# A graph network on one core: results in place, loads five groups ahead, and one-hot and window copies exchanged between VectorE and GpSimd in the node-spreading stages

### What does this kernel compute?

```python
# layer 2: add the attention sums of the edges, then normalise
x = x + segment_sum(xt[row] * alpha, col)
h = relu(layernorm(x))
# layer 3: a SAGE convolution, used twice
def _sage_conv(x, edge_index, W_l, b_l, W_r):
    agg = segment_sum(x[src], dst) / max(deg, 1)
    return agg @ W_l.T + b_l + x @ W_r.T
h = relu(_sage_conv(h, edge_index, W1_l, b1, W1_r))
x = x + _sage_conv(h, edge_index, W2_l, b2, W2_r)
```

### What does the change do?

In `spread_nodes`, for all three calls: the loaded rows get a ring of 12, the result is written over them and stored from there (the tensors `xo` and `sum` go); row loads are issued five groups ahead of the queue's other work; places are loaded for four groups at a time into a ring of 2; the one-hot is made by VectorE; all window copies are made by GpSimd; ScalarE normalises a group before it takes the next group's deviation.

```diff
-        IN = 4
+        IN, WIDE = 12, 4 * W
-        x = c.sb(n("x"), [P, IN, W]); lr = c.sb(n("place"), [P, IN, W], U8)
+        x = c.sb(n("x"), [P, IN, W]); lr = c.sb(n("place"), [P, 2, WIDE], U8)
...
         def _(sp):
+            def load(q):
+                if q >= IN:
+                    sp.wait_ge(out_s[(N0 + q - IN) % 3], 16 * ((N0 + q - IN) // 3 + 1))
+                    if norm is not None:
+                        sp.wait_ge(h_s, L0 + q - IN + 1)
...
+                sp.dma_start(x[:, q % IN, :], rows(added, q)).then_inc(x_s[(N0 + q) % 4], 16)
+
+            def load_places(m):
+                if m >= 2:
+                    sp.wait_ge(hot_s, N0 + 4 * m - 4)
...
-            for q in range(Q + 4):
...
+            for q in range(-5, Q + 5):
+                if 0 <= q + 5 < Q:
+                    if (q + 5) % 4 == 0:
+                        load_places((q + 5) // 4)
+                    load(q + 5)
                 if 0 <= q - 3 < Q:
                     store(q - 3)
...
         def _(pool):
...
-                if norm is not None:
-                    copy_windows(pool, regs, q)
...
-                pool.tensor_scalar(pl[:, b, :], lr[:, k, :], K["row_no"][:, 0:1], None, ALU.is_equal).then_inc(hot_s, 1)
+                if q >= 2:
+                    pool.wait_ge(turned_s, N0 + q - 1)
+                for j in range(GROUP):
+                    ins = pool.tensor_copy(tile(win[:, q % 2, :], j), Z[:, bass.ds(at[j], P)])
+                ins.then_inc(win_s, 1)
...
         def _(v):
+            def places(q):
+                m, r = divmod(q, 4)
+                v.wait_ge(l_s[m % 2], places_in(stage, m))
+                if q >= 2:
+                    v.wait_ge(spread_s, N0 + q - 1)
+                v.tensor_scalar(pl[:, q % 2, :], lr[:, m % 2, r * W:(r + 1) * W], K["row_no"][:, 0:1], None, ALU.is_equal
+                                ).then_inc(hot_s, 1)
...
+                t = x[:, q % IN, :]
+                v.tensor_tensor(t, t, pB[q % 2][:], ALU.add).then_inc(yo_s if relu else xo_s, 1)
...
-            if norm is None:
-                copy_windows(v, regs, 0)
+            places(0)
             for q in range(Q + 2):
-                if norm is None and q + 1 < Q:
-                    copy_windows(v, regs, q + 1)
                 if norm is not None and 0 <= q - 2 < Q:
                     scale(q - 2)
+                if q + 1 < Q:
+                    places(q + 1)
                 if 0 <= q - 1 < Q:
                     result(q - 1)
...
-                act.activation(xo[:, o, :], yo[:, q % 2, :], ACT.Relu).then_inc(xo_s, 1)
+                act.activation(x[:, q % IN, :], x[:, q % IN, :], ACT.Relu).then_inc(xo_s, 1)
...
                 if norm is not None:
+                    if 0 <= q - 2 < Q:
+                        normed(q - 2)
                     if 0 <= q - 1 < Q:
                         deviation(q - 1)
-                    if 0 <= q - 2 < Q:
-                        normed(q - 2)
```

More of the change, by code:

```diff
@@ L1592, in spread_nodes @@
         c = Ctx(nc, st)
-        IN = 4
+        IN, WIDE = 12, 4 * W
         n = lambda s: f"{tag}_{s}"
-        x = c.sb(n("x"), [P, IN, W]); lr = c.sb(n("place"), [P, IN, W], U8)
-        win = c.sb(n("win"), [P, 2, W]); zr = c.sb(n("zr"), [P, 2, W]); pl = c.sb(n("hot"), [P, 2, W]); xo = c.sb(n("xo"), [P, 3, W])
+        x = c.sb(n("x"), [P, IN, W]); lr = c.sb(n("place"), [P, 2, WIDE], U8)
+        win = c.sb(n("win"), [P, 2, W]); zr = c.sb(n("zr"), [P, 2, W]); pl = c.sb(n("hot"), [P, 2, W])
         if norm is not None:
@@ L1599, in spread_nodes @@
             sd = c.sb(n("sd"), [P, 2, GROUP]); rs = c.sb(n("rs"), [P, 2, GROUP]); nm = c.sb(n("nm"), [P, 2, GROUP])
-        if relu:
-            yo = c.sb(n("sum"), [P, 2, W])
         pW = [c.ps(n(f"pW{b}"), [P, W]) for b in range(2)]; pB = [c.ps(n(f"pB{b}"), [P, W]) for b in range(2)]
-        x_s, l_s, out_s, hout_s = (S[m] for m in ("node_x_in", "node_place_in", "node_x_out", "node_h_out"))
+        x_s, l_s, out_s, hout_s = (S[m] for m in ("node_x_in", "place_in", "node_x_out", "node_h_out"))
         bn_s, mv_s, sd_s, rs_s, nm_s, h_s = (S[m] for m in ("node_bn", "node_mv", "node_sd", "node_rs", "node_nm", "node_h"))
@@ L1608, in spread_nodes @@
         block = st.enter_context(nc.Block())
-        Q, N0 = GROUPS, K["node_passes"] * GROUPS
-        L0, B0 = N0 - GROUPS, N0 - 2 * GROUPS
+        Q, stage = GROUPS, K["node_passes"]
+        N0, L0 = stage * GROUPS, (stage - 1) * GROUPS
         K["node_passes"] += 1
@@ L1614, in _ @@
         def _(sp):
+            def load(q):
[3 more added lines that the diff above has]
+                        sp.wait_ge(h_s, L0 + q - IN + 1)
+                if q >= 4:
+                    sp.wait_ge(x_s[(N0 + q) % 4], 16 * ((N0 + q) // 4))
+                sp.dma_start(x[:, q % IN, :], rows(added, q)).then_inc(x_s[(N0 + q) % 4], 16)
+            def load_places(m):
+                if m >= 2:
+                    sp.wait_ge(hot_s, N0 + 4 * m - 4)
+                wide = min(WIDE, NODES_PAD - m * WIDE)
+                sp.dma_start(lr[:, m % 2, 0:wide], K["place_d"][m * WIDE:m * WIDE + wide].partition_broadcast(P)).then_inc(l_s[m % 2], 16)
             def store(q):
                 sp.wait_ge(xo_s, N0 + q + 1)
-                sp.dma_start(rows(out, q), xo[:, (N0 + q) % 3, :]).then_inc(out_s[(N0 + q) % 3], 16)
+                if q >= 3:
+                    sp.wait_ge(out_s[(N0 + q) % 3], 16 * ((N0 + q) // 3))
+                sp.dma_start(rows(out, q), x[:, q % IN, :]).then_inc(out_s[(N0 + q) % 3], 16)
             def store_h(q):
                 sp.wait_ge(h_s, L0 + q + 1)
-                sp.dma_start(rows(norm, q), hn[:, (N0 + q) % 3, :]).then_inc(hout_s[(L0 + q) % 3], 16)
-            for q in range(Q + 4):
[L1624 to L1631, removed]
+                sp.dma_start(rows(norm, q), hn[:, q % 3, :]).then_inc(hout_s[(L0 + q) % 3], 16)
+            for q in range(-5, Q + 5):
[3 more added lines that the diff above has]
+                    load(q + 5)
                 if 0 <= q - 3 < Q:
@@ L1639, in _ @@
                     sp.wait_ge(hout_s[k], 16 * ((L0 + Q - 1 - k) // 3 + 1))
[L1641 to L1648, removed]
         @block.gpsimd
         def _(pool):
-            regs = [[pool.alloc_register(n(f"pwin{b}{j}")) for j in range(GROUP)] for b in range(2)]
+            regs = [pool.alloc_register(n(f"win{j}")) for j in range(GROUP)]
@@ L1653, in _ @@
             for q in range(Q):
-                k, b = (B0 + q) % IN, q % 2
-                if norm is not None:
-                    copy_windows(pool, regs, q)
-                pool.wait_ge(l_s[k], 16 * ((B0 + q) // IN + 1))
+                at = offsets(pool, regs, K["win_row"], q * GROUP, EDGES_PAD)
                 if q >= 2:
-                    pool.wait_ge(spread_s, N0 + q - 1)
-                pool.tensor_scalar(pl[:, b, :], lr[:, k, :], K["row_no"][:, 0:1], None, ALU.is_equal).then_inc(hot_s, 1)
+                    pool.wait_ge(turned_s, N0 + q - 1)
@@ L1662, in _ @@
+                for j in range(GROUP):
+                    ins = pool.tensor_copy(tile(win[:, q % 2, :], j), Z[:, bass.ds(at[j], P)])
+                ins.then_inc(win_s, 1)
         @block.vector
         def _(v):
-            regs = [[v.alloc_register(n(f"win{b}{j}")) for j in range(GROUP)] for b in range(2)]
+            def places(q):
[5 more added lines that the diff above has]
+                                ).then_inc(hot_s, 1)
@@ L1666, in result @@
             def result(q):
-                k, o = (N0 + q) % IN, (N0 + q) % 3
                 v.wait_ge(spread_s, N0 + q + 1)
[L1669 to L1679, removed]
+                v.wait_ge(x_s[(N0 + q) % 4], 16 * ((N0 + q) // 4 + 1))
@@ L1681, in stats @@
+                t = x[:, q % IN, :]
+                v.tensor_tensor(t, t, pB[q % 2][:], ALU.add).then_inc(yo_s if relu else xo_s, 1)
             def stats(q):
-                b, o = q % 2, (N0 + q) % 3
+                b = q % 2
                 v.wait_ge(xo_s, N0 + q + 1)
                 for j in range(GROUP):
-                    ins = v.bn_stats(bs[:, b, j, :], tile(xo[:, o, :], j))
+                    ins = v.bn_stats(bs[:, b, j, :], tile(x[:, q % IN, :], j))
                 ins.then_inc(bn_s, 1)
@@ L1736, in normed @@
                 for j in range(GROUP):
-                    ins = act.activation(tile(hn[:, o, :], j), tile(xo[:, o, :], j), ACT.Relu, bias=nm[:, b, j:j + 1], scale=rs[:, b, j:j + 1])
+                    ins = act.activation(tile(hn[:, q % 3, :], j), tile(x[:, q % IN, :], j), ACT.Relu, bias=nm[:, b, j:j + 1],
+                                         scale=rs[:, b, j:j + 1])
                 ins.then_inc(h_s, 1)
             def positive(q):
-                o = (N0 + q) % 3
                 act.wait_ge(yo_s, q + 1)
-                if q >= 3:
-                    act.wait_ge(out_s[o], 16 * ((N0 + q) // 3))
```

(2 more changed lines are left out.)

### What does the profiler show before the change?

How to read it: one execution, slowest core, us unless ns; L and a number is a source line. 1 busy time by engine, 2 the same in 40 slices (tenths; PEclk the granted TensorE clock), 3 DMA queues, 4 the chain that set the end, 5 groups by cost and what they waited for, 6 DMA issues and landing times. The chain is left out here.

```text
span 3917.1 us, 68682 instructions
## 1 busy us (share of the span) xinstructions
PE 2925.6 (75%) x17690; PEld 2289.6 (58%) x17690; DVE 2347.1 (60%) x8720; ACT 1918.3 (49%) x4321; POOL 2635.3 (67%) x3102
## 2 busy tenths in 40 slices
PE   6887999999957779996444442666557778799888
PEld 4664555555537768885232331555457767677787
DVE  6775666666654458885111117866656656566666
ACT  9984666666645457775222320256653334423222
POOL 6767999999967742223777761467767756677676
PEclk9998999999979999997555555677879999999999
DMA  2213444444438776663111110067778867799888
GB/s 69 62 44 116 138 138 138 138 137 138 136 98 262 236 239 216 225 221 93 26 27 27 26 24 3 1 205 250 250 224 258 253 212 242 226 334 358 289 268 258
DMA packets 446213, 646.76 MB, mean 165 GB/s; under 512 B 81445, under 2 KB 172786, under 8 KB 445826
## 3 DMA queue, kind: packets, MB, share of 16 engines
q1 hardware_dynamic: 408194, 577.67, 45.0%
q0 software_dynamic: 37632, 64.70, 6.5%
HBM read 358.62 MB, written 257.80 MB: 157 GB/s over the span
## 5 line engine op out<-in xcount | busy, mean ns | idle before, releaser
L838 POOL DMA_INDIRECT e_rows<-h,src_row x392 | 400.7, 1022 | 119.3 <-issue 116.6
L1660 POOL TENSOR_SCALAR s_hot<-s_place,row_no 128x512 f32<-128x512 uint8 x196 | 314.0, 1605 | 177.1 <-DMA s_place<-place_d 165.8
L639 ACT ACTIVATE gru_h<-gru_x,gru_nm,gru_rs 128x128 f32<-128x128 f32 x392 | 161.6, 483 | 284.5 <-DVE gru_nm L589 284.5
L1092 POOL COPY gin_win<-sums 128x128 f32 x392 | 99.8, 297 | 292.0 <-PE gin_pW L1214 280.1
L1299 DVE BATCH_NORM_STATS2 gat_bn<-gat_rows_in 128x6 f32<-128x128 f32 x196 | 42.8, 281 | 414.1 <-DMA gat_rows_in<-x,src_row 414.1
L871 DVE TENSOR_TENSOR sums<-sums,e_pS 128x128 f32 x588 | 169.9, 289 | 196.9 <-PE e_pS L957 118.6
L916 ACT ACTIVATE e_side_T<-e_pT 128x512 f32<-128x512 f32 x196 | 106.7, 595 | 360.5 <-PE e_pT L965 360.5
L1367 PE MATMUL gat_pT<-ident,gat_h 128*128 128x128 f32 x196 | 54.6, 434 | 298.1 <-ACT gat_h L1334 298.1
L957 PE MATMUL e_pS<-e_hot,e_rows 128*128 128x128 f32 x1176 | 173.4, 293 | 132.6 <-DMA e_rows<-h,src_row 100.6
L1779 PE MATMUL s_pB<-s_zr,s_hot 128*128 128x128 f32 x1568 | 216.7, 281 | 74.2 <-issue 39.1
L1722 ACT ACTIVATE s_zr<-s_pW 128x512 f32<-128x512 f32 x196 | 117.0, 597 | 314.2 <-PE s_pW L1769 314.2
(11 more groups left out here) (325 smaller groups left out, 9323.7 us busy)
## 6 DMA issues: line engine op xcount, KB each, us to landing
e_side_rows<-h SPq DMA_DIRECT2D x196, 256.0 KB, 4.4
gru_x<-in_x SPq DMA_DIRECT2D x98, 256.0 KB, 2.7
gru_win<-sums SPq DMA_DIRECT2D x392, 64.0 KB, 1.9
x<-gru_x SPq DMA_DIRECT2D x98, 256.0 KB, 2.2
h<-gru_h SPq DMA_DIRECT2D x98, 256.0 KB, 2.0
q<-e_side_out SPq DMA_DIRECT2D x98, 256.0 KB
gin_x<-x SPq DMA_DIRECT2D x98, 256.0 KB, 4.4
gin_q<-q SPq DMA_DIRECT2D x98, 256.0 KB, 4.0
```

What stands on the lines that cost most here:

```text
L639: ins = act.activation(tile(h1[:, o, :], j), tile(x[:, q % IN, :], j), ACT.Relu, bias=nm[:, c % 2, 1, j:j + 1], scale=rs[:, c % 2, 1, j:j ...
L838: pool.indirect_dma_start(g[:, k * GROUP + j, :], None, table, bass.IndirectOffsetOnAxis(K["src_row"][:, i:i + 1], 0), bounds_check=NODES_ ...
L1660: pool.tensor_scalar(pl[:, b, :], lr[:, k, :], K["row_no"][:, 0:1], None, ALU.is_equal).then_inc(hot_s, 1)
```

### What were the times without the change?

| | before |
|---|---|
| median of 3 runs | 3924.73 us |
| the profiled execution, its own time | 3919.03 us |
| its span | 3917.1 us |
| mean granted TensorE clock | 0.868 |
| TensorE busy | 2925.6 us (75%) |
| GpSimd busy | 2635.3 us (67%) |
| VectorE busy | 2347.1 us (60%) |
| ScalarE busy | 1918.3 us (49%) |

### Faster or slower?

The kernel now needs 4.0% less time.

| | before | after |
|---|---|---|
| median | 3921.02 us (4 runs, 3913.05 to 3931.47) | 3763.53 us (4 runs, 3761.23 to 3766.51) |
| ratio | | 0.9597, 95% interval 0.9572 to 0.9623 |
| span of the profiled execution | 3917.1 us | 3759.4 us |
| gn, s1, s2 | 345.6, 250.3, 222.8 us | 308.2, 181.5, 181.5 us |

The change took 157 us off, more than twice the 59 us that were forecast. The lengths of the stages run from the issue of a stage's first load to the issue of its last store, as the trace lists them. Together the three lost 147.5 us of the 157.7 us of span. Of the other 10.2 us, 7.6 us lie ahead of gn's first load, in code that is the same in both kernels; that is within what runs of the kernel before differ by.

A forecast was written before the change was run, and what follows sets the result against it. It took TensorE to bound s1 and s2 and VectorE gn after the change; gains of 34 us (s1), 7 us (s2) and 18 us (gn) sum to 59 us, so 3925 - 59 = 3866 us, 3835 to 3898 in 8 of 10 cases.

The forecast's parts named there:

- the wait for places: In s1, before the change: GpSimd's one-hot stands idle 93.3 us until a place load lands, holding up TensorE.
- TensorE as the bound of s1 and s2 afterwards: In s1 and s2: TensorE's window and spreading passes remain as the limit, about 220 us for each stage.
- VectorE as that of gn: In gn: VectorE, already busy 230.2 us or 2.35 us a group, is the bound and also gets the one-hot.
- the wait that was forecast: In gn: VectorE's wait for the deviation from ScalarE stays at 35.7 us in all, 0.36 us a group.
- GpSimd's 1.609 us for the one-hot: In s1, before the change: GpSimd's time for the one-hot, named as part of what holds TensorE up.
- The slower outcome of about 3945 us: In gn: serial VectorE chain plus 0.7 us a group waiting for TensorE, gn 390 us; slower by over 0.3%: 0.04.
- TensorE's floor in s1 and s2: In s1 and s2: matmul lines of 105.2 + 104.9 us over 96 groups, about 2.15 us a group, plus some 9 us.
- 34 and 7: In s1 and s2: forecast gains in us, from 254 and 227 us to about 220 us each.
- 332 us, 3.28 us a group: In gn: 321 us for the groups with about 11 us at the ends, a gain of 18 us from 350 us.
- put at 0.57 us: In gn: time the one-hot adds to VectorE per group, from 571 ns for the same operation of another stage.

### Why was the prediction right in direction and wrong in size?

The kernel goes over the nodes three times, in the stages gn (which also normalises), s1 and s2, each in 98 groups of 512 nodes. For each group, a one-hot matrix is made from the loaded places, TensorE spreads the sums with it, and VectorE adds the loaded rows.

**The main cause** of the 157 us is the time at which the place loads are issued. Before, the load of a group's places went out only after the result and the one-hot four groups earlier, and took 3.9 us (median) to land; a turn of that loop, from a result to the one four groups on, took 8.9 us in the mean in s2, 10.0 us in s1 and 13.7 us in gn. With the place loads of the old kernel sent four groups earlier, into a ring of 8 in place of 4, and nothing else changed, the kernel took 3783.5 us against 3915.5 us beside it: 132 us, and the three stages fell from 345.6, 250.3 and 222.8 us to 287.6, 201.7 and 201.3 us. The width of the loads matters little: the changed kernel with place loads of one group in place of four, issued as early, took 3768.6 us against 3763.5.

**The exchange of engines** is the smaller part, and on top of early loads its sign depends on the stage. With the exchange and the old loads the kernel took 3855.7 us against 3918.3, 63 us less, and VectorE's one-hot waited for places 109.5 us of 210 in s1. So the two gains do not add up: 132 and 63 us alone, 157 us together. On top of early place loads, the exchange and the rest give 20 us each in s1 and s2 (201.7 and 201.3 to 181.5 us): with the copies on VectorE, TensorE's weight loads waited 13.9 us of 155 for them, about 18 us over the stage; with the copies on GpSimd, TensorE is without idle time. In gn the one-hot on VectorE costs about 20 us: 308.2 us with the change, 289.6 us with all its loads but the one-hot left on GpSimd and ScalarE in its old order (which of these two makes the difference was not tried apart; VectorE is busy 254.8 us in the one and 220.3 us in the other). So 20 + 20 - 20 = 20 us, which is the distance from 3783.5 to 3763.5 us.

**What was right.** The prediction named the wait for places as part of what held up s1, TensorE as the bound of s1 and s2 afterwards, and VectorE as that of gn. All three show: s1's one-hot waits 0.7 us for places (93.3 us before), TensorE has 0.0 us of idle time in s1, and in gn VectorE is busy 254.8 of 309 us and waits 35.7 us for the deviation, just the wait that was forecast. It set GpSimd's 1.609 us for the one-hot beside that wait as a reason; with GpSimd keeping the one-hot, s1 still fell to 201.7 us, so the wait was most of it. The slower outcome of about 3945 us, with a wait of 0.7 us a group for TensorE in gn, did not come: VectorE's sum there waited 0.0 us.

**The step that failed** is the size of TensorE's floor in s1 and s2, "about 2.15 us a group" and 220 us a stage, from the sum of the busy times of its two matmul lines, 105.2 + 104.9 us over 96 groups. It accounts for 69 of the 98 us by which the forecast fell short: s1 and s2 together lost 110 us and not 41. (The division is off as well: 210.1 us over 96 groups is 2.19 us, which would have left s1 a gain of 30 us and s2 one of 3.) The spans of the two lines overlap, so that adding them counts time twice; the 194.8 us that the prediction quotes for TensorE's busy time over the whole of s1 is already less than their sum. The timeline of the kernel after, on TensorE in s1:

```profile
3199.96 1.06 PE L1775 MATMUL s_pB<-s_zr,s_hot 128*128 128x128 f32 x8
3200.86 1.06 PE L1765 MATMUL s_pW<-w1l,s_win 128*128 128x128 f32 x8
3201.75 1.06 PE L1775 MATMUL s_pB<-s_zr,s_hot 128*128 128x128 f32 x8
3202.64 1.06 PE L1765 MATMUL s_pW<-w1l,s_win 128*128 128x128 f32 x8
```

Eight passes show 1.06 us (the profile models where a matmul ends), yet the next eight start 0.89 us after them, so a group needs 1.79 us, and 98 groups 175 us. The two lines of the kernel after still add up to 95.1 + 94.7 us over 90 groups, 2.11 us a group, while groups pass every 1.79 us: the sum of the lines can't tell a full TensorE from one with gaps. Even the busy time of the window holds such tails; it was 194.8 us in s1 before and 178.3 us after, for the same work. The Trainium skill, in "Perfetto Trace Analysis", section "Identifying the Most-Contended Engine", states that matmul busy time is a poor measure of how near the engine is to its limit and that the weight loads' busy share should be taken, beside one other measure. The trace agrees within 2 us: the weight loads were busy 183.0 us in s1 before, and s1 ended at 181.5 us. With the weight loads' busy times before, 183.0 us in s1 and 183.7 us in s2, in place of 220 the forecast would have gained 67 and 39 us from the measured 250.3 and 222.8 us, where 68.8 and 41.3 us came, in place of 34 and 7.

**In gn** the mechanism was right and the terms too large. It was to take 332 us, 3.28 us a group, and took 308.2; this is 19 us more of the 98. The timeline of the kernel after, on VectorE in gn:

```profile
2702.22 0.16 DVE L1700 SCALAR_TENSOR_TENSOR gn_nm<-gn_mv,gn_rs 128x4 f32<-128x4 f32 x1
2702.30 0.48 DVE L1671 TENSOR_SCALAR gn_hot<-gn_place,row_no 128x512 f32<-128x512 uint8 x1
2702.70 0.68 DVE L1678 TENSOR_TENSOR gn_x<-gn_x,gn_pB 128x512 f32<-128x512 f32 x1
...
2705.77 0.68 DVE L1678 TENSOR_TENSOR gn_x<-gn_x,gn_pB 128x512 f32<-128x512 f32 x1
```

A group passes every 3.07 us. The one-hot was put at 0.57 us, took 0.488 us in the mean, and the next instruction starts 0.40 us after its start; the product that scales the mean fell from 225 to 163 ns. VectorE's instructions overlap back to back too, so that its lines in gn add up to 270.5 us while it is busy 254.8 us; its busy time grew by 26 us (from 228.7 us), not by the 56 us of 98 one-hots. What was missed altogether is that gn would have been shorter still with GpSimd keeping the one-hot (287.6 us with the place loads alone sent earlier): the bound before was the wait for places, not GpSimd's 1.56 us. In the steady 330 us of gn before:

```profile
POOL gn_hot L1660 <- DMA gn_place<-place_d: 88.2, 78, 3.5
```

The last 10 us of the 98 lie outside the three stages, where the prediction expected no difference.

### What carries over to other kernels?

When an engine idles for a load whose issue waits for that engine's own result some groups back, count the loop: turn time over groups in flight is the price of a group, and one more ring turn for that small load can be worth more than a faster engine. For the floor of a pipelined engine take the distance between the starts of successive blocks at full flow, not the sum of spans. Try an exchange of engines stage by stage: on top of early loads, the same one brought 20 us in two stages here and cost 20 us in the third.

### What was not expected of the hardware?

The same comparison of 128x512 uint8 to f32 takes GpSimd 1.56 to 1.61 us and VectorE 0.488 us, a ratio of 3.2 to 3.3, while a 128x128 f32 copy from `sums` takes 295 ns on GpSimd and 288 ns on VectorE in s1 in the mean (294 and 221 ns in the median of s1 and s2). The Trainium skill's "GPSIMD Engine Reference", section "4.1 Engine selection", calls one-input work on GpSimd roughly line-rate; the copies come near that, the comparison doesn't.

The granted clock of TensorE in gn rose from 0.80 to 0.97 of its full 2.4 GHz, although TensorE was busy less: 160.6 of 309 us after, 206.5 of 346 us before. Before, it went back and forth between its two levels, 1.2 and 2.4 GHz, all through the stage; after, it stood at 2.4 GHz from 2565 to 2845 us. Before, TensorE had waited up to 3.3 us at a time for window copies; after, it waits at most 1.6 us at a time, in every group, for ScalarE's copy. With the exchange and the old loads it waited up to 3.0 us at a time, and the clock was 0.94. TensorE was not full in gn in any of these kernels, but its passes lie on the loop of the kernel before (335 ns each in the mean there, 292 ns after, for the spreading); how much of gn's gain came back with the clock was not tried apart.

Moving 318 GB/s at a DMA busy share of 0.92 to 0.93 held nothing up in s1 and s2: TensorE showed no wait in the steady part of either.
